# Token rows fetched two pieces ahead, and the last dense weight loads issued among the gathers of the results

## The diff under test

Rows: x_rows has two buffers as before; the turn and the split of piece t now stand in step t - 2 and not t - 1, and the first two pieces are turned and split during the last group of attention. GpSimd issues `load_rows` one place earlier. In a pass, TensorE's second half of the first product now stands behind the last two attention products. The side work of the last block's norm starts one step later. Weights: those of passes 16 and 17 are loaded behind the wait for the stores of all pieces, those of 18, 19 and 20 behind the third, the seventh and the eleventh gather. Three stores of the output move from GpSimd's queue to ScalarE's.

```diff
@@ -135,7 +135,7 @@
                    (_first[NG + 2] + 3, _first[NG + 2] + 4, *(_first[NG + 3] + k for k in (2, 3, 4, 5, 6)))))
         _last = ("choose", "rank")
     else:
-        _when = (N_STEPS + k for k in (1, 2, 3, 4, 5, 6, 7, 7, 8, 9, 10, 10, 11, 11, 12, 13, 14))
+        _when = (N_STEPS + k for k in (2, 3, 4, 5, 6, 7, 7, 8, 8, 9, 10, 10, 11, 11, 12, 13, 14))
         _last = ("gates", "gates_turn", "b2_add")
     for _n, _what in zip(_when, (*NORM_PARTS * ("normalise",), "project", "norm_2", "root_2", "root_2_end", "norm_2x", "x2_turn",
                                  "logits", "route", "shares", "top", *_last)):
@@ -143,6 +143,7 @@
 for _k in range(PLAN_PARTS):
     at_step(FIRST_STEP[-2] + 3 + _k, "plan", _k)
 at_step(FIRST_STEP[-1] + 6, "rows_turn", 0)
+at_step(FIRST_STEP[-1] + 9, "rows_turn", 1)
 at_step(N_STEPS + 11, "x_split", NB - 1)
 for _b in range(NB - 1):
     at_step(N_STEPS + N_SORTED + (6, 8, 9)[_b], "gather", _b)
@@ -151,6 +152,7 @@
     if _t + 2 >= N_SORTED:
         at_step(N_STEPS + _t + 2, "piece_turn", _t)
 LAST_SIDE = max(SIDE)
+LATE_PARTS = {(0, 0, 2): N_PASS - 3, (0, 1, 2): N_PASS - 2, (1, 0, 2): N_PASS - 1}
 
 
 MISC_USERS = ("q_operand", "small_weights", "expert_weights", "project", "x2_turn", "logits", "rank", "gates_turn",
@@ -162,8 +164,8 @@
     for n in range(LAST_SIDE + 1):
         yield from (w for w in SIDE.get(n, ()) if w[0] in MISC_USERS)
         m = n - N_STEPS
-        if 0 < m + 1 < N_SORTED and m >= 0:
-            yield "rows_turn", m + 1
+        if 0 <= m < N_SORTED - 2:
+            yield "rows_turn", m + 2
         if 2 <= m < N_SORTED:
             yield "piece_turn", m - 2
 
@@ -540,12 +542,6 @@
                 else:
                     nc.gpsimd.dma_start(to, w_dram[P * (t - N_SORTED):P * (t - N_SORTED) + P, :]).then_inc(parts_in[t % W_BUFS], 16)
 
-            def send_out(b):
-                pool.wait_ge(out_ready, b + 1)
-                tiles = slice(TB * b, TB * b + TB)
-                nc.gpsimd.dma_start(out.rearrange("a (i p) d -> p (a i) d", p=P)[:, tiles, :], x_sb[:, tiles, :]
-                                    ).then_inc(out_sent, 16)
-
             def load_rows(t):
 
                 pool.wait_ge(misc_filled, MISC_USE["rows_turn", t - 2] if t >= 2 else MISC_USE["q_operand", len(UNITS) - 1])
@@ -571,16 +567,18 @@
             load_rows(0)
             load_rows(1)
             for t in range(W_BUFS):
+                if t == W_BUFS - 1:
+                    load_rows(2)
                 load_parts(t)
             for m in range(N_SORTED):
-                if m + 2 < N_SORTED:
-                    load_rows(m + 2)
+                if m + 3 < N_SORTED:
+                    load_rows(m + 3)
                 if m >= 1:
                     load_parts(m + 3)
-            for t in range(N_SORTED + 3, N_PASS - 2):
-                load_parts(t)
             for b in range(2):
                 pool.wait_ge(y_stored[b], 16 * ((N_SORTED + 1 - b) // 2))
+            for t in range(N_SORTED + 3, N_PASS - 3):
+                load_parts(t)
             pool.wait_ge(y_planned, 1)
             for b in range(NB - 1):
                 for k in range(TOPK):
@@ -588,14 +586,8 @@
                         nc.gpsimd.indirect_dma_start(y_got[:, b, k, i, :], None, y_sorted,
                                                      bass.IndirectOffsetOnAxis(y_index[:, b, k, i:i + 1].bitcast(U32), 0)
                                                      ).then_inc(y_fetched[b], 16)
-                if b == 0:
-                    load_parts(N_PASS - 2)
-                    load_parts(N_PASS - 1)
-                if b == 1:
-                    send_out(0)
-            send_out(1)
-            send_out(2)
-            pool.wait_ge(out_sent, 16 * (NB - 1))
+                        if (b, k, i) in LATE_PARTS:
+                            load_parts(LATE_PARTS[b, k, i])
 
         @block.scalar
         def _(act):
@@ -698,6 +690,13 @@
                         act.wait_ge(ring_drained, s + 1)
                         fs = slice(2 * half, 2 * half + 2)
                         nc.scalar.copy(h_hi[:, m % 2, fs, :], h_sb[:, m % 2, fs, :]).then_inc(h_high, 1)
+
+            for b in range(NB - 1):
+                act.wait_ge(out_ready, b + 1)
+                tiles = slice(TB * b, TB * b + TB)
+                nc.scalar.dma_start(out.rearrange("a (i p) d -> p (a i) d", p=P)[:, tiles, :], x_sb[:, tiles, :]
+                                    ).then_inc(out_sent, 16)
+            act.wait_ge(out_sent, 16 * (NB - 1))
 
         @block.vector
         def _(dve):
@@ -1206,8 +1205,8 @@
                     dve.wait_ge(y_ready, gated)
                 for what, a in sorted(SIDE.get(n, ()), key=lambda w: (w[0] == "o_copy") == (n < N_STEPS)):
                     side(what, a)
-                if 0 <= m < N_SORTED - 1:
-                    split_rows(m + 1)
+                if 0 <= m < N_SORTED - 2:
+                    split_rows(m + 2)
                 if 0 <= m < N_PASS:
                     h_rest(m, 0)
 
@@ -1460,8 +1459,6 @@
                     first(m, 0)
                 for what, a in SIDE.get(n, ()):
                     side(what, a)
-                if 0 <= m < N_PASS:
-                    first(m, 1)
                 if n == 0:
                     weights(7, EARLY_W)
                 if n < N_STEPS:
@@ -1471,8 +1468,10 @@
                     keep_warm(3)
                 for done in values_at(n):
                     values(done)
-                if 0 <= m < N_SORTED - 1:
-                    side("rows_turn", m + 1)
+                if 0 <= m < N_PASS:
+                    first(m, 1)
+                if 0 <= m < N_SORTED - 2:
+                    side("rows_turn", m + 2)
                 if 0 <= m - EXPERT_LAG < N_PASS:
                     second(m - EXPERT_LAG)
                 if 2 <= m < N_SORTED:
```

## What the kernel has to compute

```python
# x: (1, 2048, 128); 16 heads of 8; 8 experts with F = 512; two experts for each token
def layer(x):
    x = x + attention(layernorm(x))      # chunked mask: own chunk of 100 or up to 50 keys ahead; softmax; @ Wo + bo
    return x + moe(layernorm(x))
def moe(x):
    probs = softmax(einsum('bsd,ed->bse', x, gate_w))
    topk_probs, topk_idx = top_k(probs, 2)
    oh = one_hot(topk_idx, 8)
    h = gelu(einsum('bsd,fed,bske->bskf', x, w1, oh) + b1[topk_idx])     # tanh form
    y = einsum('bskf,def,bske->bskd', h, w2, oh) + b2[topk_idx]
    return sum(y * topk_probs[..., None], axis=-2)
```

## The kernel as it stood

| what | value |
|---|---|
| time, median of 3 (lowest to highest) | 513.0 us (511.61 to 514.02) |
| the profiled execution: its time, its span | 512.29 us, 510.6 us |
| busy share of the span | TensorE 85%, ScalarE 79%, VectorE 57%, GpSimd 29% |
| first matmul of pass 0 / of pass 13 | 343.47 / 434.05 us |
| a pass of the sorted pieces where nothing is waited for | 6.4 us (first products at 386.18 and 392.57) |
| twelve first-product matmuls of a pass at granted clock 1.00 | 2.74 us on the chain of waits |
| a dense pass where nothing is waited for | 5.44 us (454.94 to 460.38) |
| from a load of one pass's dense weights (1 MB) to its landing | 5.4 us, median |
| from the store of a piece to its landing, in the last stage | 3.5 us, median |
| granted clock, share of full speed, of the whole span | 0.976 |
| first gather starts / last gather ends on GpSimd | 456.24 / 494.68 us |
| from the last gather to its landing, as the chain of waits has it | 2.45 us |
| last store of the output is issued | 499.23 us |

### Its profile

How to read it: one execution, slowest core, us unless ns; L and a number is a source line. 1 busy time by engine, 2 the same in 40 slices (tenths; PEclk the granted TensorE clock), 3 DMA queues, 4 the chain that set the end, 5 groups by cost and what they waited for, 6 DMA issues and landing times.

```text
span 510.6 us, 8600 instructions
## 1 busy us (share of the span) xinstructions
PE 436.1 (85%) x3223; PEld 212.8 (42%) x3223; DVE 292.8 (57%) x727; ACT 404.7 (79%) x499; POOL 145.7 (29%) x152
## 2 busy tenths in 40 slices
PE   1975889879999999899999999997999998899750
PEld 1875222223222323222122212225788886687630
DVE  6798694676534554522475542115778869556571
ACT  1468879878999989999989999998687788678420
POOL 6111000210060000058891432012233420028760
PEclk9998999999999999999999999999899999999895
DMA  7505911000010200014453021604576775764611
GB/s 196 172 22 182 401 39 20 6 8 12 12 54 1 72 6 7 10 35 156 195 227 115 24 71 51 208 6 129 157 246 217 240 242 198 241 226 124 239 57 41
DMA packets 24729, 59.53 MB, mean 117 GB/s; under 512 B 3512, under 2 KB 11112, under 8 KB 20848
## 3 DMA queue, kind: packets, MB, share of 16 engines
q0 software_dynamic: 6992, 37.75, 21.9%
q1 hardware_dynamic: 14480, 14.67, 9.9%
q10 hardware_dynamic: 3216, 6.55, 3.5%
HBM read 35.88 MB, written 20.99 MB: 111 GB/s over the span
## 4 chain that ended last, share of the span: by engine, by line
PE 32%; ACT 27%; issue 13%; POOL 6%; DVE 5%; DMA 0%; ACTq 0%; DVEq 0%; POOLq 0%
ACT probs L673 25%; PE pv L1415 8%; PE ring L1437 7%; PE pv L1453 6%; POOL y_got L588 6%; PE ring L1398 4%; PE misc L1217 3%; DVE probs L1186 1%; PE misc L1307 1%; PE misc L1316 1%; DMA y_got<-y_sorted,y_index 0%; ACT h_sb L695 0%; DVE h_lo L1175 0%; POOL w_parts L541 0%; ACT h_hi L700 0%
## 5 line engine op out<-in xcount | busy, mean ns | idle before, releaser
L673 ACT ACTIVATE probs<-ring 128x1024 f32<-128x1024 f32 (+10 forms) x316 | 270.4, 1024 | 21.7 <-PE ring L1398 20.9
L1415 PE MATMUL pv<-probs,v_op 128*32 128x512 f32 (+11 forms) x1376 | 158.6, 533 | 9.5 <-DVE probs L1186 8.3
L1398 PE MATMUL ring<-q_op,k_op 64*128 64x512 bf16 (+11 forms) x688 | 107.2, 348 | 13.6 <-ACT probs L673 6.5
L1186 DVE TENSOR_TENSOR probs<-probs,mask 128x400 f32<-128x400 f32 (+11 forms) x76 | 46.2, 629 | 73.3 <-ACT probs L673 73.0
L1398 PEld LDWEIGHTS ring<-q_op,k_op 64*128 64x128 bf16 x688 | 27.0, 93 | 143.4 <-ACT probs L673 123.6
L1175 DVE TENSOR_TENSOR h_lo<-h_sb,h_hi 128x1024 fp32r<-128x1024 f32 x42 | 51.1, 1219 | 17.5 <-ACT h_hi L700 17.5
L513 POOL DMA_INDIRECT x_sorted<-xn,slots x24 | 24.6, 1025 | 123.5 <-DVE slots L1075 117.1
L1453 PE MATMUL pv<-h_hi,w_parts 128*128 128x512 f32 x160 | 53.8, 397 | 0.0
L1415 PEld LDWEIGHTS pv<-probs,v_op 128*32 128x32 f32 x1376 | 27.9, 108 | 53.7 <-issue 38.0
L700 ACT CAST h_hi<-h_sb 128x1024 fp32r<-128x1024 f32 x42 | 44.1, 1050 | 1.3
L695 ACT ACTIVATE h_sb<-ring,b_of 128x512 f32<-128x512 f32 x52 | 32.9, 683 | 14.6 <-PE ring L1437 13.3
(11 more groups left out here) (199 smaller groups left out, 479.9 us busy)
## 6 DMA issues: line engine op xcount, KB each, us to landing
w_dram<-w_out POOLq DMA_DIRECT2D x8, 1024.0 KB, 4.2
w_parts<-w_dram POOLq DMA_DIRECT2D x8, 1024.0 KB, 5.4
x_sorted<-o_sb ACTq DMA_DIRECT2D x1, 6400.0 KB, 22.5
raw<-in_L_ffn_w_dram SPq DMA_DIRECT2D x16, 256.0 KB, 4.4
y_sorted<-y_rows SPq DMA_DIRECT2D x13, 256.0 KB, 5.6
sums<-o_sb SPq DMA_DIRECT2D x128, 16.0 KB
xnT<-gates_dram SPq DMA_DIRECT2D x8, 256.0 KB, 3.6
x_sb<-_attn_hidden_states_dram SPq DMA_DIRECT2D x4, 256.0 KB, 3.6
```

Source lines behind the costliest of these rows:

```text
L673: nc.scalar.activation(to, of, ACT.Exp).then_inc(ring_drained, 1)
L1186: nc.vector.tensor_tensor(p_cols, p_cols, mask[:, kt:kt + 1, m0:m0 + c1 - c0].to_broadcast([P, G, c1 - c0]), ALU.min).then_inc(masked, 1)
L1398: ins = nc.tensor.matmul(to, k_op[rows, 2 * g + c, P * kt:P * kt + P], q_op[rows, u % 2, c, c0:QB], start=True, stop=True, tile_position=( ...
L1415: ins = nc.tensor.matmul(pv[32 * k:32 * k + 32, c0:QB], v_op[:, kt, col:col + 32], probs[:, n % 3, k, c0:QB], start=(kt == 0), stop=(kt == ...
```

## Timing with the edit

Change in run time: -4.0%.

The changed kernel takes 492.2 us (median of 4, 491.6 to 493.1) where the kernel before takes 512.6 (median of 4, 511.6 to 514.0). The ratio is 0.960, 95% interval 0.957 to 0.963: 20.4 us less, where 9.8 were forecast. The profiled executions' spans are 491.3 and 510.6 us, a difference of 19.3 us that can be followed row by row.

What follows compares the result with a forecast made beforehand. Bounds: TensorE in the thirteen passes over sorted pieces and GpSimd's queue behind them, with the last gather's landing, VectorE's add and the store setting the end. 513.0 - 7 - 2.8 = 503.2 us, range 499.5 to 508.

Steps and rivals of the forecast that it cites:

- The step that failed: At the kernel's end: the last gather's landing, VectorE's add and the store set the end.
- the store's move: Output store moved from GpSimd to ScalarE, among the gathers: gives 0.8 us.
- The step of the gathers: After the last piece's store: gathers start 4.6 us earlier; one more load takes 0.6 back, longer gathers 2 us.
- The rows: Sorted passes 1, 2 and 11: rows split two steps ahead remove waits, about 5 plus 2 us, 7 us in all.
- the slow pass 2: Pass 2's twelve matmuls take 4.30 us, not 2.74; most of that excess should go, within the about 5 us.
- The fear that VectorE, nearly full around passes 7 to 9, would not keep up: Sorted passes 7 to 9: the 7 us gain holds only if nearly full VectorE keeps up.
- The late weights: Pass 16: weights land late, costing TensorE 1 to 2 us; pass 19's wait goes, so TensorE ends before the gathers.
- the way to a slower kernel that the prediction named: Passes 16 to 20: late weights stop TensorE 4 us five times, GpSimd waits behind; 516 us, chance of slower 0.04.

## Afterwards

### Why the prediction was wrong

**The main cause.** More came off than was forecast, and the main reason is the program's end, not the passes. The three output stores moved from GpSimd to ScalarE, and with them GpSimd's wait for their landing; that alone took 8.3 us off the kernel before (512.3 to 504.0 us), and putting the stores back on GpSimd in the changed kernel cost 9.3 us (492.2 to 501.6). After GpSimd's last wait is over, the span goes on for about 8 us in which the profile shows nothing: before, GpSimd's last store is issued at 498.89 and lands 3.6 us later, at 502.5, and the span ends at 510.6. In the changed kernel GpSimd's last gather ends at 483.67 and nothing is waited for behind it, so its ending can run while VectorE adds and the last stores are sent; the span ends 2.67 us behind the end of the last store's issue, where it was 10.98. One wait for the landed stores added to GpSimd's end, with ScalarE still storing, brought the time to 500.4 us.

**The step that failed.** The prediction let the last gather's landing, VectorE's add and the store set the end, and gave the store's move 0.8 us, the length of one issue on GpSimd. For the 11 us between the last store's issue and the end of the span it had no term: it put their change at nothing, without a reason, and they shrank by 8.3 us. The part that it did price was of the right kind: with the stores off GpSimd the last store is issued 1.3 us sooner behind the first gather (44.20 against 45.50 us in the changed kernel with and without the move; in the kernel before, 42.73 against 43.38).

**The step of the gathers, too small.** The prediction let the gathers start 4.6 us earlier because they no longer stand behind the wait for pass 14, and took back 0.6 us for one more load and 2 us for longer gathers, 2.0 us net. The start, counted from the last piece's store, came 5.43 us earlier (9.56 to 4.13 us): the store lands 2.0 us behind its issue here, not the 3.5 of the stage's median, and the two loads behind it took 2.1 us, not 1.4, as the second waited 0.74 us for a pass. The gathers' stretch grew by 2.0 us with the stores on GpSimd (37.50 to 39.55 us), against the 2.6 taken back; with the stores on ScalarE it grew by 0.8 us in all (to 38.30). The weights' part, added to a kernel that had the rows' part, took 5.0 us off (506.6 to 501.6).

**The rows, right in mechanism, a little too large.** The prediction had 5 us for passes 1 and 2 and 2 us for pass 11. All three waits are gone: 1.76 + 1.82 + 1.99 = 5.6 us. The rows' part alone took 5.7 us off (512.3 to 506.6): 6.3 us in the passes, of which 0.7 was lost again in longer gathers. The rest of the 7 us was the slow pass 2 of the profiled execution, 4.30 us for twelve matmuls (which the prediction set against 2.74 us of the chain of waits; the timeline's own figure for such a pass is 2.99). The granted clock fell to 0.50 there, from 360.0 to 362.5 us. With the stores alone moved, that pass waited the same 1.82 us, kept a clock of 1.00 and ran its matmuls in 2.99 us: the prediction counted as a cost of the wait what the wait alone does not bring. The fear that VectorE, nearly full around passes 7 to 9, would not keep up was unfounded; from pass 0 to the last piece's store it took 95.2 to 95.3 us in all four kernels with the rows' part.

**The late weights.** TensorE was to lose 1 to 2 us at pass 16 and to gain pass 19's wait, and to end ahead of the gathers. It lost nothing: pass 16's load is issued at 442.31, its first matmul starts at 448.57, one pass of 5.44 us behind pass 15's at 443.13, and no dense pass waits for weights. So the way to a slower kernel that the prediction named, 4 us lost at each of five passes, did not come about. TensorE ends ahead of the gathers, as said: VectorE waits 3.08 us for the last of them.

**The sum.** Forecast 7 + 2.0 + 0.8 = 9.8 us. Measured, part upon part: 5.7 for the rows, 5.0 for the weights, 9.3 for the stores, which makes 20.0 of the 20.4 us. The mis-sized term is the stores, and of their 9.3 us some 8.3 are the shorter end of the program, which the sum left out: 8.5 us of the 10.2 that the three terms differ by in sum (-1.3, +3.0, +8.5).

### What to carry to other kernels

Compare the span's end with the last instruction that the profile shows, and ask which engine ends its program last: here the span went on for about 8 us behind GpSimd's last wait and for about half a microsecond behind SyncE's, so in a program like this one GpSimd shouldn't be the one that waits for the final stores. Let an engine with a cheap ending send and await the output, and let GpSimd's program end with its last necessary issue. And before a slow stretch is priced into a sum, read the granted clock in it and look whether a second execution has it too.

### What was not expected of the hardware

- The end of GpSimd's program. From the landing of the last store it waited for to the end of the span: 8.1 us before (502.5 to 510.6), 8.0 with the stores put back (491.96 + 3.7 to 503.7), 7.9 with the wait alone (485.94 + 2.3 to 496.1). SyncE, which waits for its own last store in every kernel, has 0.46 us from that landing (488.24 + 2.6) to the end of the span in the changed kernel; ScalarE, which waits for its stores there, has 1.4 us (487.64 + 2.3), so its ending takes no longer than that.
- In the changed kernel GpSimd's last instruction ends 7.6 us ahead of the span's end, so its ending takes at most 7.6 us there and is hidden with little or nothing to spare. What GpSimd does in these 8 us no row shows, and it stays open; so does whether a program without transfers through GpSimd's queue would have them too.
- The granted clock over the span was 0.963 to 0.986 in these profiles; in the first 100 us it was anywhere from 0.93 to 0.98, and pass 0 began anywhere from 343.38 to 347.76 us in kernels whose order up to there is nearly the same. Spans of single profiles are therefore compared by stretches between events, not by their totals.
